# Attention: both halves of a unit's scores handed over at once; second layer norm: the GpSimd share moved to VectorE

## The diff under test

In the attention, TensorE waits once per unit, before the first score matmul, until ScalarE is done with both buffers of the unit before. ScalarE waits once per unit, until all four score matmuls of the unit are done, and its wait for the transposes of unit u-3 is dropped (the score matmuls of unit u come behind them on TensorE). In the second layer norm VectorE takes all 16 chunks; the GpSimd function, its temporary and TensorE's wait at the start of the feed-forward part go.

```diff
@@ phC_pe
                             lhs = qbuf[:, hh * T + tt * 128:hh * T + (tt + 1) * 128]
+                            p.w(t, "s_act_exp", 2 * u)
                             for sh in range(2):
-                                p.w(t, "s_act_exp", 2 * u - 1 + sh)
                                 for n2 in range(NS2):
@@ phC_act
+                        p.w(s, "s_pe_sc", 2 * u + 2)
+                        p.w(s, "s_dve_p", u - 1)
                         for sh in range(2):
                             h0, h1 = sh * (T // 2), (sh + 1) * (T // 2)
-                            p.w(s, "s_pe_sc", 2 * u + 1 + sh)
-                            if sh == 0:
-                                p.w(s, "s_dve_p", u - 1)
-                                p.w(s, "s_pe_tr", u - 2)
@@ second layer norm
-                t33 = Em("t33", [128, TH], BF16)
...
                             for c in range(NCC):
-                                if c % 3 == 2:
-                                    continue
                                 cs = slice(c * TH, (c + 1) * TH)
                                 p.w(v, "s_dve", p.cnt["s_dve"])
                                 p.inc(v.tensor_mul(t32[:], xn2[:, cs], ab2[:]),
...
-                        def phE2_g3(g):
-                            p.w(g, "s_dve", e2mark[0])
-                            for c in range(NCC):
-                                if c % 3 != 2:
-                                    continue
-                                cs = slice(c * TH, (c + 1) * TH)
-                                p.w(g, "s_pool", p.cnt["s_pool"])
-                                p.inc(g.tensor_mul(t33[:], xn2[:, cs], ab2[:]),
-                                      "s_pool")
-                                p.w(g, "s_pool", p.cnt["s_pool"])
-                                p.inc(g.tensor_add(xn2[:, cs], t33[:], bma2[:]),
-                                      "s_pool")
-                        block.gpsimd(phE2_g3)
@@ phE4_pe
-                            p.w(t, "s_pool", bE4["s_pool"])
```

More of the change, by code:

```diff
@@ L801, in build_nc @@
                         block.scalar(phE2_s2)
-                        e2mark = [0]
                         def phE2_v3(v):
@@ L809, in phE2_v3 @@
                                 op0=ALU.mult, op1=ALU.mult), "s_dve")
-                            e2mark[0] = p.cnt["s_dve"]
                             for c in range(NCC):
-                                if c % 3 == 2:
-                                    continue
                                 cs = slice(c * TH, (c + 1) * TH)
```

## The computation

```python
x = x + attn(layernorm(x), wq, bq, wk, bk, wv, bv, wo, bo)
x = x + ffn(layernorm(x), proj1, proj1_bias, proj2, proj2_bias)

# attn, after q, k, v and the rotation by head index
scores = jnp.einsum('btkgd,bskd->bkgts', qg, k) * scale
scores = scores + tril(ones((T, T)))      # the mask is ADDED: +1 on and below the diagonal
p = jax.nn.softmax(scores, axis=-1)       # so every one of the 2048 columns counts
out = jnp.einsum('bkgts,bskd->btkgd', p, v).reshape(B, T, C) @ wo.T + bo

# ffn
h = gelu(x @ proj1.T + proj1_bias)        # exact gelu
out = h @ proj2.T + proj2_bias
```

## Where the time went without the edit

| | before |
|---|---|
| time, median of 2 runs | 3638.54 us (3637.48 to 3639.59) |
| time of the profiled execution | 3639.11 us |
| its span, slowest core | 3637.5 us (cores 3629.4 to 3637.5) |
| TensorE matmul busy | 3170.1 us (87%) |
| VectorE busy | 1448.1 us (40%) |
| ScalarE busy | 997.8 us (27%) |
| GpSimd busy | 85.2 us (2%) |
| score matmuls L478 | 293.4 us busy, 90.9 us idle before them |
| exponentials L539 | 554.1 us busy, 308.2 us idle before them |
| VectorE copies L559 | 312.0 us busy, 96.1 us idle before them |

### One profiled run, no edit

The page is one execution under the profiler, slowest core; times in us unless marked ns, Lnnn a source line. Parts: engine busy times, 40 slices in busy tenths (PEclk is TensorE's granted clock), DMA queues, the critical chain, the costliest instruction groups (busy, mean ns, idle before and its releaser), DMA issues.

```text
span 3637.5 us, 52295 instructions; the slowest of 8 cores (3629.4 to 3637.5 us)
## 1 busy us (share of the span) xinstructions
PE 3170.1 (87%) x20240; PEld 1620.8 (45%) x20240; DVE 1448.1 (40%) x2409; ACT 997.8 (27%) x1828; POOL 85.2 (2%) x84
## 2 busy tenths in 40 slices
PE   4299988888888888994899999999919999999999
PEld 1044446556565555441344444444404444444444
DVE  2512237777777775224222131222342222312223
ACT  3124456666666664112100101001021001010010
POOL 0000000000000000002000000000020000000000
PEclk8699999999999999997999999999959999999999
DMA  6112310000000001661555556566825555555566
GB/s 211 46 47 70 82 35 2 2 2 2 2 2 2 2 2 48 193 173 50 137 151 152 151 151 151 151 151 160 216 98 141 150 153 149 153 154 152 153 159 189
DMA packets 620067, 381.12 MB, mean 105 GB/s; under 512 B 7089, under 2 KB 605489, under 8 KB 615730
## 3 DMA queue, kind: packets, MB, share of 16 engines
q1 hardware_dynamic: 611762, 344.23, 35.9%
q0 software_dynamic: 8064, 33.56, 2.5%
HBM read 352.60 MB, written 25.17 MB: 104 GB/s over the span
## 4 chain that ended last, share of the span: by engine, by line
PE 74%; ACT 10%; DVE 8%; issue 5%; DMA 3%; DVEq 0%; ACTq 0%; SPq 0%; POOLq 0%
PE psh L954 24%; PE pso L974 24%; PE psqk L384 8%; ACT xn L539 7%; PE pso L643 6%; PE pvps L502 6%; DVE xn L559 3%; PE ps_t L488 2%; PE psvt L333 2%; DMA xstg<-xT 1%; PE sc L478 1%; DVE t L816 1%; DMA xn<-r1T 1%; DVE qbuf L819 1%; ACT qbuf L518 1%
## 5 line engine op out<-in xcount | busy, mean ns | idle before, releaser
L954 PE MATMUL psh<-qbuf,p1bf 128*128 128x512 bf16 x4096 | 891.1, 381 | 95.0 <-DVE p1bf L896 95.0
L974 PE MATMUL pso<-qbuf,p2bf 128*128 128x512 bf16 x4096 | 885.3, 379 | 11.7 <-ACT qbuf L990 11.7
L954 PEld LDWEIGHTS psh<-qbuf,p1bf 128*128 128x128 bf16 x4096 | 402.0, 98 | 583.1 <-issue 103.5
L539 ACT ACTIVATE xn<-sc 128x896 bf16<-128x896 f32 (+7 forms) x736 | 554.1, 774 | 308.2 <-PE sc L478 259.9
L974 PEld LDWEIGHTS pso<-qbuf,p2bf 128*128 128x128 bf16 x4096 | 400.2, 98 | 496.8 <-issue 15.4
L990 ACT ACTIVATE qbuf<-psh,b1f 128x1024 bf16<-128x1024 f32 x128 | 142.7, 1115 | 1400.0 <-PE psh L954 1400.0
L896 DVE CAST p1bf<-p1stg 128x2048 bf16<-128x2048 f32 x128 | 156.9, 1227 | 693.3 <-PE psh L954 636.2
L930 DVE CAST p2bf<-p2stg 128x2048 bf16<-128x2048 f32 x128 | 157.0, 1227 | 620.6 <-PE pso L974 529.7
L478 PE MATMUL sc<-kbuf,qbuf 128*128 128x512 bf16 x1024 | 293.4, 380 | 90.9 <-ACT xn L539 75.6
L559 DVE COPY xn<-ps_t 128x2048 bf16<-128x2048 bf16 x256 | 312.0, 1219 | 96.1 <-PE ps_t L488 96.1
L488 PE MATMUL ps_t<-ident_s,xn 128*128 128x128 bf16 x4096 | 270.7, 219 | 81.3 <-DVE xn L559 77.4
(11 more groups left out here) (88 smaller groups left out, 1256.9 us busy)
## 6 DMA issues: line engine op xcount, KB each, us to landing
p1stg<-p1T SPq DMA_DIRECT2D x128, 1024.0 KB, 7.5
p2stg<-p2T SPq DMA_DIRECT2D x128, 1024.0 KB, 7.0
wstg<-wqT SPq DMA_DIRECT2D x16, 1024.0 KB, 6.0
wstg<-woT SPq DMA_DIRECT2D x16, 1024.0 KB, 10.0
xblk<-xT SPq DMA_DIRECT2D x16, 1024.0 KB, 6.4
xstg<-xT SPq DMA_DIRECT2D x8, 1024.0 KB, 6.3
xstg<-xT POOLq DMA_DIRECT2D x8, 1024.0 KB, 6.6
r1T<-r1b POOLq DMA_DIRECT2D x16, 512.0 KB, 7.4
```

Of the source, the lines that this page charges most:

```text
L539: last = s.activation(p_sb[u % 3]()[:, il:ih], sc[sh][:, il - h0:ih - h0], AF.Exp, bias=f32(bias), scale=f32(D ** -0.5), accum_out=acc)
L954: ins = t.matmul(psh[hc % 2][:, sl], p1bf[hc % 2][:, c * 128:(c + 1) * 128], xn2[:, c * TH + ns * SWT: c * TH + (ns + 1) * SWT], start=(c ...
L974: ins = t.matmul(pso2[i % 2][:, sl], p2bf[i % 2][:, hc * 128:(hc + 1) * 128], hblk[:, hc * TH + ns * SWT: hc * TH + (ns + 1) * SWT], start ...
```

## Measured

Change in run time: +2.9%.

The changed kernel takes 3745.01 us (median of 11 runs) against 3639.42 us before. The ratio is 1.0287, with a 95% interval from 1.0274 to 1.0301: slower, by some 104 us.

A forecast was written before the change was run, and what follows sets the result against it. In the attention no engine was held to be full; three engines pass units round. From 3638.5 us, +148 us for the attention and -18 us for the second layer norm gave 3768 us, range 3715 to 3810 us.

The forecast's parts named there:

- the mechanism: Attention: the change closes a loop between TensorE and ScalarE; scores and exponentials of neighbouring units never overlap, 3.65 us a unit.
- The rival that the new loop only fills stalls that were there already: Attention: the 14.13 us group already contains stalls behind VectorE, so only the layer norm gains, about 3620 us; within 2%: 0.09.
- The term of the attention: Attention: a group of four units grows from 14.13 to 16.45 us, +148 us over 64 groups.
- The layer norm's term: Second layer norm: VectorE alone takes 24.8 us instead of 33.9 us, giving back 9.1 us a half, 18 us in all.
- the dropped wait for the transposes: Attention, ScalarE: this wait was implied already, so dropping it is worth nothing.
- The fear of a lower clock at longer pauses: TensorE: longer pauses might lower its granted clock and add to the loss; no size or separate chance given.

## Afterwards

### Why the prediction was right, and where its sizes were off

The forecast was 3768 us with a range of 3715 to 3810 us, slower by over 2%; measured was a ratio of 1.0287, 3745 us. The direction and the mechanism held, and the sum came out about 23 us too high.

**The main cause: scores and exponentials of neighbouring units no longer overlap.** A unit is one head's block of 128 query rows, and every fourth unit also has the value product on TensorE. TensorE waits until both halves of a unit's scores have been read, and ScalarE waits until all four score matmuls are done, so their times add up: 1.17 us to the first exponential and 2.42 us from there to the next unit's score matmuls are 3.59 us for an ordinary unit, where VectorE, which fixes the sums, divides and copies the transposes out, took 3.13 us a unit before. The layer norm's part of the change alone took 3621 us; with both merged waits it is 3745 us, and the attention, from the first score matmul to the last transpose, grew from 910.6 to 1035.9 us. That is 125 us of loss; of it the layer norm gives back 16 to 19 us by the traces and some 21 us by the ratio of the run that has it alone.

**The engines can no longer catch up behind the value product.** The 0.46 us by which an ordinary unit exceeds VectorE's 3.13 us make 64 x 3 x 0.46 = 88 us only, so the loss has to be counted by the group of four units. Before, ScalarE stood idle for 4.12 us behind the value product and then took the next units faster than VectorE's pace. Three rows of the kernel before, ScalarE's first exponentials of the units that follow the one at 907.63 us:

```profile
910.26 0.94 ACT L539 ACTIVATE xn<-sc 128x896 bf16<-128x896 f32 x1
...
912.49 0.92 ACT L539 ACTIVATE xn<-sc 128x896 bf16<-128x896 f32 x1
...
915.36 0.92 ACT L539 ACTIVATE xn<-sc 128x896 bf16<-128x896 f32 x1 [0.60 <-DVE xn L583]
```

From 907.63 to 915.36 us are 7.73 us for three units, and 14.13 - 7.73 = 6.40 us are left for the unit with the value product. With both waits merged three units take 3 x 3.59 = 10.77 us, and the unit with the value product takes 5.33 us, all of it TensorE's own work: by the distances between starts 0.86 us of scores, 0.90 us of transposes and 3.57 us of value product. So a group is 3.04 us longer in three units and 1.07 us shorter in the fourth: 1.97 us, 126 us over 64 groups.

**Both waits are needed for the full price.** With ScalarE's merged wait alone the attention grew by 40.9 us, with TensorE's alone by 51.2 us, with both by 125.3 us. The ordinary unit is 3.16, 3.21 and 3.59 us in the three; each wait puts about 0.4 us of score matmuls into the loop. The unit with the value product is 5.33 us in all three. So three ordinary units take 9.48, 9.63 and 10.77 us against 7.73 us, and of each increase the same 1.07 us is covered by waiting that was there before: ScalarE's idle time behind the value product fell from 4.12 to 3.06 us. That is why the first merged wait is cheap (0.68 or 0.83 us a group) and the second is not (1.29 or 1.14 us more). This step stood nowhere in the prediction, which took the two together.

**The rival that the new loop only fills stalls that were there already** (about 3620 us) failed, but half of its picture was true. Before, VectorE's work did lie on the path of a group. These rows of the kernel before, from VectorE's timeline, show it:

```profile
904.13 1.22 DVE L559 COPY xn<-ps_t 128x2048 bf16<-128x2048 bf16 x1
...
908.85 1.23 DVE L559 COPY xn<-ps_t 128x2048 bf16<-128x2048 bf16 x1 [1.52 <-PE ps_t L488]
...
912.00 1.22 DVE L559 COPY xn<-ps_t 128x2048 bf16<-128x2048 bf16 x1
...
915.13 1.21 DVE L559 COPY xn<-ps_t 128x2048 bf16<-128x2048 bf16 x1
```

The copy at 908.85 us waits for TensorE, which had the value product; two units of VectorE's work follow without a wait (915.13 - 908.85 = 6.28 us); 1.36 us later, at 916.49 us, TensorE can start the transposes ahead of the next value product, and 6.49 us after their start (902.36 to 908.85 us in this group) the next such copy begins. These make the 14.13 us of a group, and VectorE has two of its four units in them. With the division on VectorE cut by 0.26 us a unit, the kernel before fell from about 3641 to 3603 us, by 0.53 us a group or twice 0.26 us, while the changed kernel stayed at 3745 us. The stalls behind VectorE were real and they vanished: TensorE's idle time ahead of the transposes went from 81.3 to 3.9 us. But the new loop is longer than VectorE's work by 3.59 - 3.13 = 0.46 us in each ordinary unit, so it took the pace over instead of filling gaps.

**The term of the attention was mis-sized, +148 us against +125 us.** The prediction priced an ordinary unit at 3.65 us and the unit with the value product at 5.50 us; they take 3.59 and 5.33 us. Three times 0.06 and 0.17 us make 0.35 us a group and 22 us over 64 groups; that leaves 126 us. The handover from the last score matmul's end to ScalarE takes 0.15 to 0.16 us (1.17 or 1.18 less 1.02 us), not the 0.21 us that the prediction worked out from the row of a single pair of matmuls. And the prediction added the whole 1.03 us of the score matmuls to the time from transposes to scores, although the transposes start 0.86 us after the first score matmul (903.18 to 904.04 us): the matmul row's duration ends later than the next instruction starts. Distances between starts should be summed, not a start distance plus a duration.

**The layer norm's term was right.** Forecast were 18 us. The traces show 10.4 us up to the feed-forward's first matmul in one half, and 8.6 us over all that follows, the other half included; with this part alone they show 9.4 and 6.7 us, and a ratio of 0.9941 (0.9924 to 0.9959). Beside GpSimd a VectorE operation on 128x1024 took 2.42 us and alone it takes 0.69 us. So the five chunks on GpSimd had taken ten operations of 0.80 us from VectorE, 8.0 us, and slowed ten of those that stayed by 1.73 us each, 17.3 us: a loss of 9.3 us a half, which is the 33.9 less 24.6 us of the rows. The Trainium skill, page "SBUF — State Buffer", section "Who interferes with whom", states that a VectorE instruction with two SBUF inputs contends with a GpSimd instruction that reads SBUF; these rows agree, 2.42 us beside it and 0.69 us without.

**That the dropped wait for the transposes is worth nothing was argued, and no run isolates it.** It is only missing together with ScalarE's merged wait; with that wait alone an ordinary unit was 3.16 us, as worked out without any effect of the dropped one. TensorE's dropped wait for GpSimd was not parted from the layer norm's change either.

**The clock did not matter.** The granted clock is 1.00 of full speed (the level of 2.4 GHz) between 700 and 1300 us in both kernels, though TensorE was busy for 495.16 us of them before and 413.49 us after. The fear of a lower clock at longer pauses did not come true; TensorE's pauses in an ordinary unit are 1.67 to 1.68 us long.

The Trainium skill, page "Perfetto Trace Analysis", section "Optimizing Tensor Performance", advises that independent matmul groups rotate through PSUM banks, so that emptying one overlaps the next group's matmuls. The runs agree: the buffers are still two after the change, but with both waits merged they work as one, and the attention takes 125 us more.

### What to carry to other kernels

Two buffers only overlap producer and consumer while each side waits for one buffer at a time. Here each merged wait put one half's score matmuls, about 0.4 us, into the loop, and with both the two engines ran in turn. Price a loop between two engines by the distances between starts in the timeline, and compare whole groups with it, not ordinary units alone: a loop that is only 0.03 us above the old pace (3.16 against 3.13 us) still cost 41 us, because the engines could no longer catch up behind the value product. Shortening an engine's work a little in both versions is a cheap way to see which engine sets the pace in each; the share of the cut that comes through says how much of that engine's work lies on the path.

### What the hardware showed that was not expected

Halving the division's columns from 2048 to 1024 (bf16, VectorE) took it from 0.75 to 0.49 us only, not to a half: 0.26 us for 1024 columns. An estimate from these two rows, by the same slope, is 0.23 us that do not depend on the columns. VectorE's work therefore fell by 0.26 us a unit where 0.37 us were expected.

In the second layer norm a GpSimd operation (2.38 us) and a VectorE operation (2.42 us) ran in step, one of each every 2.52 us, though VectorE needs 0.69 us for its own. VectorE lost 1.73 us on each operation; what GpSimd lost is not shown, since no row has its operation alone.
